# A graph-attention and expert kernel: the first batch of queries ahead of the values

## What was changed

TensorE's one filler matmul ahead of the values (keep_busy(1)) goes. In its place tile 3 is turned and the first batch of queries made, ahead of values(0). The loop turns tile t+4 instead of t+3, and has only the second batch of queries, after values(7). ScalarE normalises tiles 3 and 4 and takes the first batch ahead of take_v(0); in the loop it normalises t+5 and splits t+4. VectorE's order follows: find_moments(3) comes behind take_xT(3), find_moments(4) stays between take_v(1) and take_v(2).

```diff
@@ TensorE
             route_values()
-            keep_busy(1)
+            turn_xn(3)
+            pe.wait_ge(fold_ready, 1)
+            queries(0)
             pe.wait_ge(route_ready, 1)
             for t in range(T - 2):
                 values(t)
-                if t + 3 < T:
-                    turn_xn(t + 3)
-                if t % CHUNKS_PER_BANK == CHUNKS_PER_BANK - 1:
-                    queries(t // CHUNKS_PER_BANK)
+                if t + 4 < T:
+                    turn_xn(t + 4)
+                if t == 2 * CHUNKS_PER_BANK - 1:
+                    queries(1)
@@ VectorE
             take_route()
+            take_xT(3)
             dve.wait_ge(x57_loaded, 16)
             find_moments(3)
             take_v(0)
-            take_xT(3)
             find_shift(3)
+            take_xT(4)
             take_v(1)
-            take_xT(4)
             dve.wait_ge(x_loaded, 32)
             find_moments(4)
+            take_xT(5)
             take_v(2)
             find_shift(4)
-            take_xT(5)
+            take_xT(6)
             for t in range(3, T - 2):
                 take_v(t)
-                if t + 3 < T:
-                    take_xT(t + 3)
+                if t + 4 < T:
+                    take_xT(t + 4)
                 if t == CHUNKS_PER_BANK:
                     take_q(0)
@@ ScalarE
             take_xnT(2)
+            normalise(3)
             take_route()
-            normalise(3)
+            take_xnT(3)
             take_biases()
+            normalise(4)
+            act.wait_ge(bias_ready, 1)
+            take_queries(0)
             for t in range(T - 2):
                 take_v(t)
+                if t + 5 < T:
+                    normalise(t + 5)
                 if t + 4 < T:
-                    normalise(t + 4)
-                if t + 3 < T:
-                    take_xnT(t + 3)
-                if t % CHUNKS_PER_BANK == CHUNKS_PER_BANK - 1:
-                    take_queries(t // CHUNKS_PER_BANK)
+                    take_xnT(t + 4)
+                if t == 2 * CHUNKS_PER_BANK - 1:
+                    take_queries(1)
```

## The program it belongs to

```python
x = x + gnn(layernorm(x), adj, adj, Wq, bq, Wk, bk, Wv, bv)    # x: 1354 x 256, adj: 1354 x 1354
x = x + ffn(layernorm(x)[None], router_w, w1, b1, w2, b2, gamma, beta)[0]

def gnn(x, s, e, ...):
    q, k, v = x @ Wq.T + bq, x @ Wk.T + bk, x @ Wv.T + bv
    return softmax(q @ k.T * scale + s + e) @ v
def ffn(x, ...):      # 8 experts, hidden 1024, the best 2 of each row
    h = relu(x @ w1[e] + b1[e]) @ w2[e] + b2[e]
    out += gate[e] * (layernorm(x + h) * gamma[e] + beta[e])
```

## The kernel as it stood

| what | us |
|---|---|
| median of three runs | 348.22 (347.52 to 351.0) |
| the profiled execution, its own time | 349.3 |
| its span in the profile | 347.5 |
| TensorE (PE) busy | 326.1, 94% of the span |
| VectorE (DVE) busy | 288.4 |
| ScalarE (ACT) busy | 223.9 |
| GpSimd (POOL) busy | 199.2 |

### Its profile

One profiled execution on the slowest core, in us unless ns is written; L12 is line 12 of the kernel. 1 busy time (PEld: TensorE's weight loads), 2 busy tenths in 40 slices (PEclk: granted clock), 3 DMA queues, 4 the chain that ended last, 5 costly groups with the idle time before them and its releaser, 6 DMA issues.

```text
span 347.5 us, 8733 instructions
## 1 busy us (share of the span) xinstructions
PE 326.1 (94%) x2558; PEld 311.2 (90%) x2558; DVE 288.4 (83%) x905; ACT 223.9 (64%) x529; POOL 199.2 (57%) x188
## 2 busy tenths in 40 slices
PE   7999899999999999999889999999999999999940
PEld 4888799999999999998789999999999999999940
DVE  4764558888888988989599999999999999899970
ACT  4673544444444447886848788788788788878800
POOL 2183103322222256875688887888887787776541
PEclk9999999999999999999999999999999999999995
DMA  8999974343331256765557767676676676677121
GB/s 258 328 351 349 414 291 148 127 125 125 121 121 50 70 181 156 225 202 156 152 169 173 226 204 169 197 239 166 188 249 167 168 251 183 160 229 201 19 31 15
DMA packets 31812, 63.89 MB, mean 184 GB/s; under 512 B 3566, under 2 KB 21948, under 8 KB 31660
## 3 DMA queue, kind: packets, MB, share of 16 engines
q1 hardware_dynamic: 24300, 54.90, 47.2%
q0 software_dynamic: 6416, 7.66, 12.8%
q10 hardware_dynamic: 1072, 1.05, 1.0%
HBM read 55.72 MB, written 7.88 MB: 183 GB/s over the span
## 4 chain that ended last, share of the span: by engine, by line
PE 74%; DMA 8%; DVE 7%; issue 5%; POOL 2%; ACT 1%; POOLq 1%; DVEq 1%; SPq 0%
PE psum L678 24%; PE psum L687 20%; PE psum L557 11%; PE psum L577 10%; DMA out<-y_out,slot_row 5%; PE psum L569 3%; PE psum L530 2%; DMA router<-router_w 2%; DMA slots<-ent,slot_i 2%; PE psum L664 1%; PE psum L516 1%; DVE pT_lo L880 1%; POOL slots L1409 1%; DVE h_lo_even L1091 1%; DVE xf_now L944 1%
## 5 line engine op out<-in xcount | busy, mean ns | idle before, releaser
L678 PE MATMUL psum<-xT_slot,w_now 128*128 128x128 f32 x928 | 108.5, 275 | 0.0
L678 PEld LDWEIGHTS psum<-xT_slot,w_now 128*128 128x128 f32 x928 | 106.1, 192 | 0.0
L1439 POOL DMA_INDIRECT out<-y_out,slot_row x29 | 63.4, 2185 | 19.6 <-DVE y_out L1074 7.5
L1409 POOL DMA_INDIRECT slots<-ent,slot_i x22 | 24.7, 1124 | 47.8 <-DVE ent L956 43.4
L1401 POOL TENSOR_TENSOR rstd<-var,minus_half 128x1 f32<-128x1 f32 x40 | 31.2, 780 | 28.1 <-DMA slots<-table_init 13.2
L1267 ACT ACTIVATE w_hi_even<-w_sb 128x2048 fp32r x15 | 28.7, 1913 | 19.7 <-PE psum L687 19.6
L687 PE MATMUL psum<-w_hi_even,h_hi_even 128*128 128x256 f32 x120 | 35.1, 293 | 2.9 <-DVE h_lo_even L1091 2.9
L1082 DVE TENSOR_TENSOR w_lo_even<-w_sb,w_hi_even 128x1024 fp32r<-128x1024 f32 x30 | 36.6, 1219 | 0.1
L1267 ACT ACTIVATE w_hi_odd<-w_sb 128x2048 fp32r x14 | 26.8, 1912 | 15.1 <-PE psum L687 14.9
L1430 POOL TENSOR_TENSOR xb_slot<-x_slot,norm_sb 128x256 f32<-128x256 f32 x29 | 31.4, 1084 | 8.7 <-PE psum L664 7.8
L1309 ACT ACTIVATE hT_even<-psum,b1T 128x128 f32<-128x128 f32 x120 | 34.1, 366 | 1.0 <-PE psum L678 0.5
(11 more groups left out here) (184 smaller groups left out, 826.3 us busy)
## 6 DMA issues: line engine op xcount, KB each, us to landing
w_now<-w SPq DMA_DIRECT2D x29, 1024.0 KB, 5.1
w_sb<-w SPq DMA_DIRECT2D x8, 1024.0 KB, 12.0
adj_sb<-adj SPq DMA_DIRECT2D x10, 677.0 KB, 4.4
norm_sb<-norm_rows SPq DMA_DIRECT2D x1, 3072.0 KB, 16.2
out<-x_res SPq DMA_DIRECT2D x11, 128.0 KB
xf_rows<-xf_now SPq DMA_DIRECT2D x11, 128.0 KB
xf_early<-xf_now SPq DMA_DIRECT2D x7, 128.0 KB, 1.8
x_res<-x SPq DMA_DIRECT2D x3, 256.0 KB, 5.3
```

The lines of the kernel that those rows point to most:

```text
L678: m = pe.matmul(psum[:, 2 * u + b, f * P:(f + 1) * P], w1_now[:, u, c, at:at + P], xT_slot[:, u, c, :], start=(c == 0), stop=(c == DC - 1))
L1409: pool.indirect_dma_start(slots, bass.IndirectOffsetOnAxis(ap=slot_i[0:rows, t, k:k + 1], axis=0), ent[0:rows, t, k, :], None).then_inc(sl ...
L1439: pool.indirect_dma_start(out, bass.IndirectOffsetOnAxis(ap=slot_row[:, i:i + 1], axis=0), y_out[:, u], None, compute_op=ALU.add).then_inc ...
```

## Forecast, written ahead of the run

The prediction took the front's chain of waits through TensorE, ScalarE and VectorE as the bound. Filler removed, later query block and uncovered loop waits, less old stalls, netted about +1.6 us: 349.7 us predicted (349.8 in the sum), range 347.7 to 351.5.

## On the chip

The edit cost 1.0% of the run time.

The changed kernel took 351.75 us (median of seven executions) against 348.22 us: a ratio of 1.0101, with an interval of 1.0070 to 1.0132. It is slower by 1%.

The account below looks back on a forecast made before the run.

Parts of the forecast that it names:

- The direction: Whole kernel: slower, net about +1.6 us; chances 0.02 faster by over 1%, 0.90 within 1%, 0.08 slower by over 1%.
- The start of the query block: Front, after tile 3 is turned and split: query block expected at 13.45 us, against 13.0 for the values before.
- The claim that the filler's loss costs nothing as long as the clock stays full: Front, ahead of the values: removing the 0.96 us filler costs nothing if the granted clock stays full.
- The waits in the loop: Front's loop: TensorE waits about 1.0 us at tile 5, 1.0 at values(4), 0.5 at tile 8; old stalls 1.2 returned.
- The sum: Front's values end at 30.5 us in place of 28.84 to 29.0; net about +1.6 us.
- A front that is later is an end that is later, one for one: From front to kernel end: scores and softmax follow TensorE's front, so the end moves by what that finish moves.
- The way to the other side: Front's loop: VectorE catches up at tile 5's stall, TensorE runs without gaps from 13.45 to 28.4; time 347.8 us.

## Review

### Why the prediction was wrong

I predicted 349.7 us, at most 351.5; the kernel took 351.75. The direction and the total of the loop's waits were right. The step that failed was the clock: the prediction let the removed filler cost nothing, on the condition that the clock stayed full, and gave that condition no price. In the traced execution half clock cost 2.3 us of a front that grew by 4.59 us (the front is the time from the router matmuls to the first scores). The start of the query block was undersized too, by 0.7 us.

**The claim that the filler's loss costs nothing as long as the clock stays full.** The prediction said this and the condition did not hold. In the profiled execution of the changed kernel TensorE stood at half clock from about 12 to 18.6 us. The twelve matmuls of the query block took 4.95 us (14.11 to 19.06) against 2.88 us (17.42 to 20.30) before, +2.07, and the turning of tile 3 took 0.69 us against 0.44, +0.25. That is 2.3 us of the 4.59 us that the front grew: the largest single part, and it was not in the sum. In this trace it is the main cause of the miss. With a filler put back in the wait the half clock ended at about 14.8 us, the front was 1.4 us shorter, and the kernel took 350.45 us instead of 351.75 (ratios to the kernel before of 1.0074 and 1.0101, whose intervals overlap). The kernel before with nothing changed but its filler taken out took 349.41 us, a ratio of 1.0037 (1.0011 to 1.0063).

The trace is of the execution that took 352.58 us, and in the times the clock weighs less. The three executions of the changed kernel with a mean clock of 0.974 or 0.975 took 351.75 to 352.58 us, the three with 0.980 to 0.984 took 350.80 to 351.16: 1.2 us apart. Even these are 1.1 us or more above the 349.7 that I predicted. The start of the query block, below, may be part of that rest; one trace does not tell.

What made the clock fall is narrower than "the wait did it", and it is not settled. It had fallen at about 12 us, at the end of 32 small matmuls (28 of 1 or 8 columns and four of 128), ahead of the wait of 1.02 us at 13.09 us. That row is in the kernel before too, whose profiled execution held full clock up to the last stage. What differs right behind it is that 0.96 us of full-width filler was there and now a turning of two small blocks and a wait is. But with the filler in the wait the clock fell at about 11.3 us, 3.4 us behind the start of the router matmuls, while the filler of the kernel before starts 3.5 us behind them: in that trace the fall came while TensorE's work was still the same in both kernels, so there a missing filler could at most have made it last longer, and cannot have begun it. That the filler matters shows in the number of executions: in the kernel before 14 of 21 had a mean clock of 0.984 or more, and in the four kernels with no filler in either place (the changed one, the one before without its filler, and the changed one with the moments moved or with the queries put back) 2 of 28. Which of them had a fall in the front, and why it comes in one execution and not in another, is not shown.

**The start of the query block.** I had it at 13.45 us, against 13.0 for the values before. At full clock, with filler in the wait and the moments ahead of take_v(0), it did start at 13.57. But the values' first matmul had been issued at 12.62 us, not at 13.0, and the changed kernel reached the block at 14.11. Counted from the router matmuls that is 5.68 us against 4.26, +1.42; less the 0.25 us of the slow turning, counted above, and the 0.2 us of a turning that left the loop, 1.0 us. The sum had about 0.3: 13.45 less 13.0, less the same 0.2.

**The waits in the loop.** Predicted: 1.0 us at the turning of tile 5, 1.0 at values(4), 0.5 at tile 8, less 1.2 of the waits of before, +1.3 in all. Measured from start to start of the matmuls around them, less their usual pitch: 1.29, 1.0 and 0.15, and 0.3 at tile 10, against 1.4 us in the kernel before: +1.34. The total is right in part by luck: the wait at tile 8 was 0.35 us shorter than predicted, and the one at tile 5 and one at tile 10, which was not foreseen, made up for it. The cause of the two large ones was as predicted: find_shift(3) behind take_v(0), and find_moments(4) ahead of take_v(2), without a query block over them. With those moments moved ahead of take_v(0) the second wait went and the first fell from 1.15 to 0.45 us; the front was 1.5 us shorter and the kernel took 350.79 us. With the query block put back behind values(3) instead, it took 349.52 us, a ratio of 1.0051 against the 1.0101 of the change.

**The sum.** 2.3 for the clock, 1.0 for the start and 1.34 for the loop make 4.6 us, the measured 4.59. Predicted were 1.6: the loop's 1.3 and 0.3 for the start.

**A front that is later is an end that is later, one for one.** The prediction took it so, and that was too simple: in the traces 4.6 us stood until the last softmax, and 3.2 us were left at the end. TensorE's waits where the expert tiles begin were 1.2 us shorter. Without this the miss would have been larger.

**The way to the other side** (the backlog on VectorE vanishes by itself, 347.8 us) did not come. It needed full clock and hardly any wait. The kernel that had it, with filler in the wait, the moments ahead of take_v(0) and GpSimd's adds of the bias held back, had a front of 20.82 us against 20.48 in the kernel before, and took 347.83 us in the one execution that can be compared; the median of the kernel before beside it was 347.73. That suggests that the new order can be made to cost next to nothing; one execution does not show it, and no gain is shown.

### What to carry to other kernels

When a filler matmul is taken out, price the work behind it at both levels of the clock, above all where a long block of full-width matmuls comes next: here a block of 2.88 us took 4.95. One trace does not tell how often the clock falls, so look at the mean clock of every execution too. A long block on TensorE is also a cover for the other engines; before moving it, list what ran under it, and move that work as well. After two repairs, look at a third engine: work that has been pulled forward can meet a neighbour that it never met before.

### What I had not expected of the hardware

- VectorE's q_lo (two inputs in SBUF) took 3.65 us beside GpSimd's unbroken row of adds and ended 0.3 us after the row did, in the kernel with the filler in the wait and the moments moved. With the moments moved alone it took 0.69 us and again ended 0.3 us after such a row. With the adds held back it took 0.41 us. In the kernel before it ran inside such a row too, in 0.50 us, and in the changed kernel in 0.46, so the collision is a matter of the moment. The Trainium skill, on the page "SBUF — State Buffer", section "Who interferes with whom", says that a VectorE instruction with two SBUF inputs contends with a GpSimd instruction that reads SBUF. Two traces agree, with the 3.65 and the 0.69 us, and k_lo, with one input in PSUM, took 0.42 us beside the same adds. The hold of 3.65 us lasted over about five adds, which took 0.70 us each (eleven in 7.66 us).
- TensorE's clock was low with no wait over 0.6 us in sight (the kernel before without its filler), behind small matmuls that count as busy: 3.68 of the 4 us from 8 to 12 us. The busy share of these 4 us did not tell what the clock would be: with filler in the wait TensorE was busy for 3.99 of them and the clock fell, and with GpSimd's adds held back as well as the moments moved it was busy for 3.82 and the clock stayed full.
